# A gated scan layer and a gated mixing layer on eight cores: the first loads go by another queue, and some additions and mixing steps change their slots

### What is the reference?

```python
# x: (8, 4096, 1024); every weight 1024 x 1024
g = x @ Wg + bg;  v = x @ Wv + bv;  d = x @ Wd + bd
x_scan = sigmoid(g) * tanh(v)
a = 0.001 + 0.998 * sigmoid(d)
h[s] = a[s] * h[s-1] + x_scan[s]            # along the sequence
y1 = layernorm(x + h)

prev = y1 shifted by one position
xr = mu_r * y1 + (1 - mu_r) * prev
xk = mu_k * y1 + (1 - mu_k) * prev
out = sigmoid(xr @ W_r.T) * (square(relu(xk @ W_k.T)) @ W_v.T)
y = layernorm(y1 + out)
```

### What was edited?

x of tiles 0 and 1 and the first block of each first-stage weight are loaded as f32 by the hardware queue into tiles that are needed only later (`y1a`, `wrb`, `wob`). VectorE casts them to bf16, and the f32 copies of x stay as the residual of tiles 0 and 1, so the second fetch of those tiles falls away. GpSimd's queue starts with weight block 1, once half of x of tile 1 has landed, and issues the later blocks in its slots. In the first stage the second half of the squares and the additions of squares stand at fixed distances from the slot of the statistics, the additions at the head of VectorE's slot, and the last two additions have a slot of their own. In the second stage the mixing steps of tile t + 1 come up to one slot later. The statistics of the second norm of tile 6 come a slot earlier. Clearing and reloading y1 for tile 0 come three slots later.

```diff
 
 STAT_AT = {0: 18, 1: 25, 2: 31, 3: 37}
 STAT_AT.update({t: 8 * t + 11 for t in range(4, T)})
-STAT_AT.update({T + t: NU + 8 * t + 11 for t in range(T - 1)})
+STAT_AT.update({T + t: NU + 8 * t + (11 if t < T - 2 else 10) for t in range(T - 1)})
 Q_STATS = {s: q for q, s in STAT_AT.items()}
 Q_FIRST = {s + 1: q for q, s in STAT_AT.items()}
 Q_SECOND = {s + 2: q for q, s in STAT_AT.items()}
...
 SQ_AT = {}
 ADD1_AT = {}
 ADD2_AT = {}
+ADD3_AT = {}
 for t in range(T):
     free = STAT_AT[t - 1] + 1 if t else 0
     for k in range(4):
         SUM_AT.setdefault(max(free, UIDX[(t, 4 + k)] + 1), []).append((t, k))
-        SQ_AT.setdefault(max(free + k // 2, UIDX[(t, 2 * k + 1)] + 2), []).append((t, k))
+        SQ_AT.setdefault(max(free, UIDX[(t, 2 * k + 1)] + 2) if k < 2 else STAT_AT[t] - 5 + k, []).append((t, k))
         if t < LAST:
             SUM_AT.setdefault(NU + 8 * t + 8, []).append((T + t, k))
             SQ_AT.setdefault(NU + 8 * t + (7, 8, 9, 9)[k], []).append((T + t, k))
-    ADD1_AT[max(free, UIDX[(t, 3)] + 2)] = t
-    ADD2_AT[max(free + 2, UIDX[(t, 7)] + 2)] = t
+    ADD1_AT[STAT_AT[t] - 3] = t
+    ADD2_AT[STAT_AT[t] - 1] = t
+    ADD3_AT[STAT_AT[t]] = t
     if t < LAST:
         ADD1_AT[NU + 8 * t + 8] = T + t
-        ADD2_AT[NU + 8 * t + 10] = T + t
+        ADD2_AT[STAT_AT[T + t] - 1] = T + t
+        ADD3_AT[STAT_AT[T + t] - 1] = T + t
 
 
 
 MIX_AT = {}
 for t in range(1, T):
     for k in range(NB):
-        at = (2, 2, 3, 3, 4, 4, 5, 5) if t == 1 else (0, 1, 1, 2, 3, 3, 4, 5)
+        at = (2, 2, 3, 3, 4, 4, 5, 5) if t == 1 else (1, 2, 2, 3, 3, 4, 5, 5)
         MIX_AT.setdefault(NU + 8 * (t - 1) + at[k], []).append((t, k))
 
 
...
             return es.enter_context(nc.semaphore(name))
         s_const, s_bpk = sem("const"), sem("bpk_in")
         s_wa = [[sem(f"w{g}{k}_in") for g in "gvd"] for k in range(NB)]
-        s_x1 = [sem(f"x1_{c}_in") for c in range(4)]
+        s_xf = [[sem(f"xf{t}_{k}_in") for k in range(NB)] for t in range(2)]
+        s_wf = [sem(f"wf_{g}_in") for g in "gvd"]
+        s_xc, s_wc = [sem("x0_cast"), sem("x1_cast")], sem("w_cast")
         s_wr, s_wk, s_wo = sem("wr_in"), sem("wk_in"), sem("wo_in")
         s_xbf = [sem(f"xbf{i}_in") for i in range(3)]
         s_xres = [sem(f"xres{i}_in") for i in range(4)]
...
 
         zx = wkb[:, :].bitcast(F32)
         zqb = zq[:, :].bitcast(BF16)
+        xf = [y1a[:, 0:NB * N], wrb[:, :].bitcast(F32)]
+        wf = wob[:, :].bitcast(F32)
         y1buf = [y1a, z1]
         xk = [xra, xbf[1]]
         xr = [xbf[0], xrb]
...
 
         @block.sync
         def _(sp):
+            def load_first(t):
+                for k in range(NB):
+                    sp.dma_start(out=xf[t][:, k * N:(k + 1) * N],
+                                 in_=xt[t][:, k * N:(k + 1) * N]).then_inc(s_xf[t][k], 16)
+
+            load_first(0)
+            for gi, w in enumerate((wg_d, wv_d, wd_d)):
+                sp.dma_start(out=wf[:, gi * 1024:(gi + 1) * 1024], in_=w[:, 0:1024]).then_inc(s_wf[gi], 16)
             sp.dma_start(out=bpk[:, :], in_=bpk_d).then_inc(s_bpk, 16)
+            load_first(1)
 
             def load_res(u):
                 t, k = UNITS[u]
-                if u >= 4:
+                if u >= 20:
                     sp.wait_ge(s_z, u - 3)
                 sp.dma_start(out=ring(xres, u, 4), in_=xt[t][:, k * N:(k + 1) * N]).then_inc(s_xres[u % 4], 16)
 
...
                     sp.dma_start(out=yt[q - T][:, 4 * h * N:(4 * h + 4) * N],
                                  in_=zcols(q, 4 * h, 4 * h + 4)).then_inc(s_yo[(q - T) % 2][h], 16)
 
-            sp.wait_ge(s_wa[0][2], 16)
-            for u in range(3):
-                load_res(u)
             for s in range(END):
-                if s + 3 < NU:
+                if 16 <= s + 3 < NU:
                     load_res(s + 3)
                 if s in Q_THIRD:
                     store(Q_THIRD[s], 0)
                 if s in Q_FOURTH:
                     store(Q_FOURTH[s], 1)
-                if s == 43:
+                if s == 46:
                     for k in range(NB):
                         load_y1(0, k)
                 if s == NU - 1:
...
                 g.dma_start(out=wvb[:, cols], in_=wv_d[:, cols]).then_inc(s_wa[k][1], 16)
                 g.dma_start(out=wdb[:, cols], in_=wd_d[:, cols]).then_inc(s_wa[k][2], 16)
 
-            load_x(0, 0)
-            load_x(0, 1)
-            load_wa(0)
-            for c in range(4):
-                g.dma_start(out=xbf[1][:, 2 * c * N:2 * (c + 1) * N],
-                            in_=xt[1][:, 2 * c * N:2 * (c + 1) * N]).then_inc(s_x1[c], 16)
-            for k in range(1, NB):
+            g.wait_ge(s_xf[1][3], 16)
+            for k in range(1, 4):
                 load_wa(k)
-                if k == 4:
-                    load_x(2, 0)
-                    load_x(2, 1)
 
             def affine(u):
                 g.wait_ge(s_sd, u + 1)
...
                 zb = zcols(t, k, k + 1)
                 g.tensor_copy(out=carry[:, k:k + 1], in_=zb[:, N - 1:N]).then_inc(s_car, 1)
                 g.wait_ge(s_car, u + 1)
-                g.wait_ge(s_xres[u % 4], 16 * (u // 4 + 1))
-                g.tensor_tensor(out=zb, in0=zb, in1=ring(xres, u, 4), op=ALU.add).then_inc(s_z, 1)
+                if t < 2:
+                    residual = blk(xf[t], k)
+                else:
+                    g.wait_ge(s_xres[u % 4], 16 * (u // 4 - 3))
+                    residual = ring(xres, u, 4)
+                g.tensor_tensor(out=zb, in0=zb, in1=residual, op=ALU.add).then_inc(s_z, 1)
 
             def pair_sum(q, k):
                 if q < T:
...
                             res_add(t, i - 16)
                 for q, k in SUM_AT.get(s, ()):
                     pair_sum(q, k)
+                if s < 4:
+                    load_wa(4 + s)
+                if s == 4:
+                    load_x(2, 0)
+                    load_x(2, 1)
                 if s in (16, 17, 25, 33, 41):
                     t = {16: 3, 17: 4, 25: 5, 33: 6, 41: 7}[s]
                     load_x(t, 0)
                     load_x(t, 1)
-                if s == 42:
+                if s == 45:
                     g.wait_ge(s_st[3][0], 16)
                     g.wait_ge(s_st[3][1], 16)
                     g.memset(bass.AP(y1a, 0, [[NB * (N + 1), 128], [N + 1, NB]]), 0.0).then_inc(s_zero, 1)
...
                     of, c = W_AT[s]
                     cols_c = slice(c * 2048, (c + 1) * 2048)
                     if of == 0:
+                        if c == 0:
+                            g.wait_ge(s_z, 16)
                         g.dma_start(out=wrb[:, cols_c], in_=wr_d[:, cols_c]).then_inc(s_wr, 16)
                     elif of == 1:
                         g.dma_start(out=wob[:, cols_c], in_=wo_d[:, cols_c]).then_inc(s_wo, 16)
...
             v.memset(zs[:, 0:N], 0.0).then_inc(s_const, 1)
             v.memset(carry[:, :], 0.0).then_inc(s_const, 1)
             v.memset(eps[:, :], EPS).then_inc(s_const, 1)
+            for k in range(NB):
+                v.wait_ge(s_xf[0][k], 16)
+                v.tensor_copy(out=blk(xbf[0], k), in_=blk(xf[0], k)).then_inc(s_xc[0], 1)
+            for gi, w in enumerate((wgb, wvb, wdb)):
+                v.wait_ge(s_wf[gi], 16)
+                v.tensor_copy(out=w[:, 0:1024], in_=wf[:, gi * 1024:(gi + 1) * 1024]).then_inc(s_wc, 1)
             v.wait_ge(s_bpk, 16)
             v.wait_ge(s_const, 4)
 
             v.tensor_scalar(out=omu[:, :], in0=bpk[:, 24:40], scalar1=-1.0, scalar2=1.0,
                             op0=ALU.mult, op1=ALU.add).then_inc(s_omu, 1)
             v.wait_ge(s_omu, 1)
+
+            for k in range(NB):
+                v.wait_ge(s_xf[1][k], 16)
+                v.tensor_copy(out=blk(xbf[1], k), in_=blk(xf[1], k)).then_inc(s_xc[1], 1)
 
             def product(u):
                 b = 3 * (u % 2)
...
                 v.wait_ge(s_zq, 4 * q + 4)
                 v.tensor_tensor(out=zq[:, 0:2 * N], in0=zq[:, 0:2 * N], in1=zq[:, 2 * N:4 * N],
                                 op=ALU.add).then_inc(s_add2, 1)
+
+            def add_third(q):
                 v.wait_ge(s_add2, q + 1)
                 v.tensor_tensor(out=acc[:, :], in0=acc[:, :], in1=zq[:, 0:2 * N], op=ALU.add).then_inc(s_add3, 1)
                 v.wait_ge(s_add3, q + 1)
...
                 v.tensor_tensor(out=zb, in0=zb, in1=bank[gidx % 6][:, :], op=ALU.mult).then_inc(s_om, 1)
 
             for s in range(END):
+                if s in ADD1_AT and s < NU + 8:
+                    add_first(ADD1_AT[s])
+                if s in ADD2_AT and s < NU + 8:
+                    add_second(ADD2_AT[s])
+                if s in ADD3_AT and s < NU + 8:
+                    add_third(ADD3_AT[s])
                 if s in Q_FIRST:
                     variance(Q_FIRST[s])
                 if s < NU:
...
                     scale(Q_THIRD[s], 0)
                 if s in Q_FOURTH:
                     scale(Q_FOURTH[s], 1)
-                if s in ADD1_AT:
```

(28 more changed lines are left out.)

### Where does the old version spend its time?

One profiled execution on the slowest core, in us unless ns is written; L12 is line 12 of the kernel. 1 busy time (PEld: TensorE's weight loads), 2 busy tenths in 40 slices (PEclk: granted clock), 3 DMA queues, 4 the chain that ended last, 5 costly groups with the idle time before them and its releaser, 6 DMA issues.

```text
span 749.3 us, 12017 instructions; the slowest of 8 cores (738.7 to 749.3 us)
## 1 busy us (share of the span) xinstructions
PE 704.0 (94%) x3271; PEld 320.5 (43%) x3271; DVE 487.7 (65%) x485; ACT 441.1 (59%) x664; POOL 373.9 (50%) x384
## 2 busy tenths in 40 slices
PE   7799999999989979899999989999999999999984
PEld 2344444444434434344444434444444444444462
DVE  0235437767777838689978768385775938668277
ACT  1244445646546536476769494793948669394743
POOL 9154766768676838659570704316060341606133
PEclk9999999999999999999999999999999999999997
DMA  8999317566668669735133421506033060511123
GB/s 114 177 174 170 84 57 143 136 148 136 183 94 216 141 159 224 165 74 181 43 113 114 137 89 50 176 0 208 20 105 121 10 216 1 172 53 69 45 113 114
DMA packets 38993, 88.91 MB, mean 119 GB/s; under 512 B 3600, under 2 KB 5648, under 8 KB 37136
## 3 DMA queue, kind: packets, MB, share of 16 engines
q1 hardware_dynamic: 31152, 67.17, 28.5%
q0 software_dynamic: 7776, 20.97, 18.2%
HBM read 75.55 MB, written 33.55 MB: 146 GB/s over the span
## 4 chain that ended last, share of the span: by engine, by line
PE 68%; DVE 9%; DMA 7%; issue 7%; POOL 5%; ACT 2%; DVEq 1%; POOLq 0%; ACTq 0%; SPq 0%
PE b L770 39%; PE b L746 26%; DMA wdb<-wd 4%; DMA y1d<-y1a 2%; DVE acc L589 2%; DMA y1d<-z 2%; DVE zq L586 2%; POOL zs L333 1%; POOL aa L314 1%; POOL z L324 1%; DVE z L577 1%; PE psm L779 1%; PE b L804 1%; DVE zqs L593 1%; PE psq L781 1%
## 5 line engine op out<-in xcount | busy, mean ns | idle before, releaser
L561 DVE TENSOR_TENSOR_SCAN z<-aa,carry,sg 128x512 f32<-128x512 f32 x48 | 68.9, 1436 | 70.3 <-POOL carry L321 42.1
L770 PE MATMUL b<-kab,wob 128*128 128x512 bf16 x448 | 97.8, 379 | 0.0
L746 PE MATMUL b<-xbf,wvb 128*128 128x512 bf16 x376 | 90.1, 383 | 7.9 <-DVE sg L549 7.7
L339 POOL TENSOR_TENSOR r<-r,y1a 128x512 f32<-128x512 f32 x32 | 37.1, 1182 | 116.0 <-DVE r L624 116.0
L324 POOL TENSOR_TENSOR z<-z,xres 128x512 f32<-128x512 f32 x48 | 89.9, 1872 | 10.1 <-POOL carry L321 10.1
L746 PE MATMUL b<-xbf,wdb 128*128 128x512 bf16 x376 | 89.2, 380 | 1.8 <-DMA wdb<-wd 1.8
L746 PE MATMUL b<-xbf,wgb 128*128 128x512 bf16 x376 | 89.2, 380 | 1.2 <-DMA wgb<-wg 1.2
L314 POOL TENSOR_SCALAR aa<-aa 128x512 f32<-128x512 f32 x64 | 50.3, 786 | 77.5 <-ACT aa L409 75.3
L442 ACT ACTIVATE rl<-b 128x512 f32<-128x512 f32 x64 | 37.8, 592 | 77.9 <-PE b L770 71.3
L403 ACT ACTIVATE sg<-b,bpk_s 128x512 f32<-128x512 f32 x64 | 43.9, 687 | 58.9 <-PE b L746 21.7
L549 DVE TENSOR_TENSOR sg<-sg,b 128x512 f32<-128x512 f32 x64 | 43.5, 680 | 50.3 <-ACT b L406 50.3
(11 more groups left out here) (118 smaller groups left out, 1195.3 us busy)
## 6 DMA issues: line engine op xcount, KB each, us to landing
xres<-xt SPq DMA_DIRECT2D x64, 256.0 KB, 6.4
yt<-r SPq DMA_DIRECT2D x14, 1024.0 KB, 5.0
y1d<-z SPq DMA_DIRECT2D x12, 1024.0 KB, 5.3
z<-y1d SPq DMA_DIRECT2D x32, 256.5 KB, 5.7
y1a<-y1d SPq DMA_DIRECT2D x24, 256.5 KB, 6.1
xbf<-xt POOLq DMA_DIRECT2D x10, 512.0 KB, 11.5
wgb<-wg POOLq DMA_DIRECT2D x8, 256.0 KB, 36.4
wvb<-wv POOLq DMA_DIRECT2D x8, 256.0 KB, 39.2
```

The source lines that it names most:

```text
L339: g.tensor_tensor(out=zb, in0=zb, in1=y1now(t, k), op=ALU.add).then_inc(s_res, 1)
L561: v.tensor_tensor_scan(out=zcols(t, k, k + 1), data0=ring(aa, u, 2), data1=ring(sg, u, 2), initial=carry[:, k:k + 1], op0=ALU.mult, op1=AL ...
L746: mm = p.matmul(out=bank[b + gi][:, :], lhsT=wt(w, k, kc), rhs=blk(xin[t % 3], kc), start=(kc == 0), stop=(kc == NB - 1))
L770: mm = p.matmul(out=bank[gidx % 6][:, :], lhsT=wt(w, k, kc), rhs=blk(rhs, kc), start=(kc == 0), stop=(kc == NB - 1))
```

### What were the times without the change?

| what | us |
|---|---|
| time before, median of 3 runs (748.22 to 785.41) | 749.91 |
| the profiled execution's own time | 750.87 |
| its span, slowest core (others 738.7 to 746.8) | 749.3 |
| TensorE busy, 94% | 704.0 |
| VectorE busy, 65% | 487.7 |
| ScalarE busy, 59% | 441.1 |
| GpSimd busy, 50% | 373.9 |
| TensorE's wait for the sum of squares that lies between 190 and 460 us, 2 waits | 3.0 |
| one mixing step on VectorE, mean of the four groups | 0.745 to 0.813 |
| one addition of two 128x1024 f32 tiles on VectorE | 1.270 to 1.376 |

### What was predicted before the run?

TensorE, working 704.0 of 749.3 us, was taken as the bound, so only shorter TensorE waits help. Start 5, first stage 7, second stage 7 and tail 1 made minus 20 us: 730 us, range 721 to 742.

### What happened to the run time?

The kernel now needs 0.53% more time.

The changed kernel takes 753.08 us in the median (751.18 to 775.19) against 748.84 us before, measured together. The ratio is 1.0053 with a 95% interval of 1.0039 to 1.0066: slower by half a per cent, about 4 us, where 20 us less had been forecast. The ratio leaves out slow executions, such as the two near 775 us, in which two cores of one die had a granted TensorE clock of 0.94 and the others one of about 0.98.

What follows compares the result with a forecast made beforehand.

Steps and rivals of the forecast that it cites:

- First stage: Rest of the first stage: 7 us off the 12.0 + 3.0 us of TensorE's waits there.
- late sums: First stage: sums of squares end only in the slot of the statistics, which can cost some of the 7 us gain.
- clearing part: First stage: clearing y1a three slots later gives 15 us, removing most of GpSimd's 16.72 us gap before its next step.
- strongest way to the other side: Next block's first weights late, late additions hold each first-stage statistic by 1.5 us; only the second stage gains: 741 us.
- Start: Kernel start: reordered loads let the third unit begin near 26 instead of 30.8 us, minus 5 us.
- transfer sum: Start: 2, 1.5, 2, then 1.5 MB at 310 GB/s; second unit ends near 22 us, third begins near 26.
- Second stage: Second stage: four mixing steps move behind the additions, so the sum of squares comes in time, minus 7 us.
- tail: End of the kernel: minus 1 us.

### Why was the prediction wrong?

The main cause: the change moves the last two additions of the squares, in the first stage, behind one more product and scan of VectorE, into the slot in which TensorE needs their sum. TensorE then waits 21.3 us for it in seven pieces of up to 4.7 us, and behind five of them its matmuls are slow. With these two additions one slot earlier and nothing else altered, these waits come to 3.6 us and the kernel takes 725.4 us instead of 753.08 (ratios to the kernel before, each from its own session: 0.9697, interval 0.9658 to 0.9735, instead of 1.0053). With only the first-stage squares and additions of the change put into the kernel before, that kernel slows from 747.2 to 772.8 us.

Point by point, as the prediction put it:

- *First stage: 7 us less, and the late sums "can cost some of it".* This is the step that failed, and it failed in sign. From the first to the eighth statistics (the matmul that sums a tile's squares, once for each of the eight tiles) the stage takes 14.4 us more (290.8 against 276.4, means of the eight cores). The clearing part was right: with the squares and additions of the first stage put back, GpSimd stands 0.20 instead of 12.22 us ahead of the clearing, and the stage takes 268.2 us, 8.2 less than before. With all of the change but these two additions a slot earlier it takes 265.7 us, 10.7 less than before, and TensorE has no wait for VectorE's products left (12.0 us before, 5.0 with the squares and additions put back). So the forecast gain was there, and the late place of the two additions took 290.8 - 265.7 = 25.1 us. The prediction saw the risk, and in its strongest way to the other side priced it at 1.5 us a statistic; the waits alone measured 21.3 / 8 = 2.7 us a statistic on the slowest core, up to 4.7, and with the slow matmuls behind them it is 25.1 / 8 = 3.1.
- *Why the price was too low.* The table puts the last two additions at the head of VectorE's slot of the statistics, which sounds early. But VectorE gets to the head of that slot only after the product and scan of the slot before, and at the seventh statistics after a mixing step too, while TensorE reaches the statistics at the end of its three products. At the seventh statistics these additions begin at 363.33 and TensorE has been ready since about 361.6. The slot numbers of two engines are not times.
- *The clock was left out.* The prediction took only waits to be worth anything and held TensorE's busy time fixed. But behind the longest wait TensorE's granted clock is 0.50, the 1.2 GHz level, and eight matmuls take 3.62 us instead of 1.89. Moving the two additions one slot forward takes 17.7 us of waits away, and TensorE's busy time also falls by 9.6 us (708.5 to 698.9) for the same 3271 matmuls. The two make 27.3, and the spans of the two slowest cores, from which both are read, differ by 750.6 - 723.8 = 26.8 us.
- *Start: 5 us less.* Not so: the first statistics come 1.7 us later than before (121.3 against 119.6), and with the loads of before the changed kernel takes 750.83 us (ratio to before 1.0041, interval 1.0025 to 1.0056) against a ratio of 1.0053 with the new ones (1.0039 to 1.0066). The prediction's transfer sum (the blocks one after the other at 310 GB/s) put the third unit, the first on weight block 1, at 26 us; it began at 31.37. Weight block 1 is asked for only when half of the second x has landed, at 23.54, and takes until 31.13 to land, while both units of the first block are through by 27.80. The sum had let those bytes follow the others without a gap.
- *Second stage: 7 us less, tail 1.* Right in mechanism and too small. The six waits for the sum after 440 us (10.4 us on the slowest core before; the prediction had counted the first of them, 2.4 us at 444.7, to the first stage) are down to one of 0.78, and TensorE is busy 50.00 of every 50 us between 450 and 700. From the eighth statistics to the end the kernel takes 335.8 instead of 348.0 us, 12.2 less. No run has the later mixing without the earlier statistics of tile 6, but the waits tell them apart in part. The six stood at the statistics of tiles 0 to 5, whose slots did not change, and are gone; those of tile 6 now wait 0.78 us, and two waits of 1.6 and 1.2 us in the last 27 us of the kernel before (for VectorE's and ScalarE's work on the last tile) are gone.

With the squares and additions of the first stage put back the kernel takes 727.49 us (ratio 0.9724, interval 0.9686 to 0.9761): for the change without them the forecast of 20 us less would have been right, but by luck. There the start takes 2.2 us more (first statistics at 121.8 against 119.6) where 5 less had been forecast, and the part from the eighth statistics on 13.8 us less where 8 had been. Open is how the 8.2 us of the first stage in that kernel divide between the later clearing and the transfers of x that fall away; the standing of GpSimd and the 10.8 us by which the sixth statistics follow sooner on the fifth (53.3 us in the kernel before, 42.5 with the additions put back, core 6) point to the clearing. Beside the late additions the two can be read apart: with the loads of before, the stage takes 297.2 us with the old second stage and clearing and 291.6 with the new ones, and 290.8 when the new loads come in too.

### What carries over to other kernels?

Before moving work to "the slot where it is needed", read from the timeline when the engine that does it really comes to that slot, and how long the chain from there to the consumer takes: here one slot decided over 26 us. Keep a chain of small dependent additions together, since a longer operation put between them counts for the engine that waits at its end. A wait of some microseconds on TensorE can cost slow matmuls behind it as well, so price it by the busy time too.

### What did the runs show of the hardware?

- The lower clock follows some waits and not others. In the changed kernel the eight matmuls behind waits of 0.78 and 1.94 us took 1.89 us; those behind waits of 3.14, 3.51, 4.08 and 4.72 us took 3.56, 3.56, 3.17 and 3.62 us. The length of the wait alone does not decide it: in the kernel before (core 6) the granted clock stayed 1.00 behind a wait of 2.65 us and was 0.61 in the 4.3 us behind one of 2.05. One of the short waits of the changed kernel in TensorE's timeline, then the two of the kernel before:

```profile
318.94 0.38 PE L820 MATMUL psq<-zqs,ones 128*128 128x512 bf16 x1 [1.94 <-DVE zqs L621]
319.18 1.89 PE L785 MATMUL b<-xbf,wgb 128*128 128x512 bf16 x8
```

```profile
224.31 1.89 PE L746 MATMUL b<-xbf,wvb 128*128 128x512 bf16 x8 [2.65 <-DVE sg L549]
...
307.67 3.19 PE L746 MATMUL b<-xbf,wvb 128*128 128x512 bf16 x8 [2.05 <-DVE sg L549]
```

- Issuing is not free on SyncE's queue: eight loads of 256 KB took 4.29 us to issue, and the next eight 5.75, so that the last f32 load of x was issued at about 14.2 us.
